# Graph layer on one core: destination ids loaded a block ahead, h stored in five pieces, gathers moved later

## The chip, the cores and the metric

The kernel runs on one core of one Trainium2 chip. The metric is the device time of one launch in microseconds. The kernel before takes 526.62 us (median of 3 runs, 525.44 to 528.91).

## The reference

One message-passing layer on 6250 nodes of 96 features and 206250 edges that are sorted by destination:

```python
h = relu(layernorm(x))
m = h[src] + edge_attr
aggr = segment_sum(m, dst, num_segments=6250)
hidden = relu(aggr @ W1 + b1)
mlp_out = hidden @ W2 + b2
out = x + (1 + eps) * h + mlp_out
```

## The kernel before

The nodes are cut into 49 blocks of 128. The loop of every engine runs over the 45 main blocks b = 0 to 44; the last four blocks (45 to 48) are "gathered" and ride along with four of the main blocks, listed in ATTACHED (14, 24, 34, 42).

**Edge features.** For each block SyncE (SP) loads four groups of 1152 edges: ids of the destinations (`dst`, 4.5 KB a group) and edge rows (`edges`, 432 KB a group), at a start that it reads from the table `e_tab` (`load`, L373 to L378). There are three buffers of each (TURN = 3). VectorE makes one-hot matrices from the ids (`edge_hots`, L762 to L771, one block ahead of use), ScalarE widens them, and TensorE sums the edge rows with 72 matmuls (`sum_edges`, L1083), after which `edges_done` rises. SP waits for `edges_done` of block b - 3 before it loads block b (L406).

**Neighbour features of the main blocks.** A matrix of counts, 128 nodes by all nodes, is built for each block. One "window" of packed keys serves two blocks: GpSimd fetches window q by an indirect DMA (`fetch(q)`, L490), VectorE turns it into keys (`pick(q)`, L680, in its block b = 2q - 2, after its first chunk), TensorE transposes them (`next_keys`, in its block 2q - 2), ScalarE copies them, and VectorE makes four chunks of one-hots per block from them (`chunk`, L599, two operations each). TensorE multiplies the chunks in eight octets (`octet`, L1077); ScalarE evicts each octet (L921); TensorE then multiplies the counts by h (`sum_slots`, L1089), one block later.

**The gathered blocks.** SP loads their sources, edge rows and destination ids (`load_gathered`, L380 to L387, 12 DMAs). GpSimd adds h[src] onto the edge rows by indirect DMAs from h in DRAM (L528, 36 for each of the four, 144 in all). The sums come from the same kind of 72 matmuls. h gets to DRAM by two large stores of SP (L410, L412).

**Tail of a block.** `next_join` adds the two halves of the sums on VectorE (L796), TensorE transposes them (L1094), applies the two layers (L1101, L1106), and VectorE adds the residual (`finish`, L786). The residual x + (1 + eps) h is made on VectorE in pieces (`residual`, L738), one after each block from block 2 on.

**Order.** Each engine's program is written out by hand and runs in order. On SP: blocks 0 to 2 are loaded, then for each b from 3: wait for `edges_done`, load block b, and behind it whatever belongs to that b (stores of h at b = 3, `load_gathered(0)` at b = 5, `load_gathered(1)` at b = 12, the output of block b - 7). On GpSimd: windows 0 to 3 are fetched early (L510, L515). Then it waits for h to be stored and for the rows of `load_gathered(0)`, and only inside the loop over gathered rows that follows are windows 4 and up fetched (L516 to L531):

```python
            fetched = WINS + 1
            fetch(WINS)
            pool.wait_ge(h_stored, 32)
            for j in range(GATHERED):
                k = gathered_buffer(j)
                pool.wait_ge(gather_in[k], (j // 2 + 1) * (2 * 16 * GROUPS))
                for g in range(GROUPS):
                    for t in range(GT):
                        if ((j * GROUPS + g) * GT + t) * FETCH_PER >= (fetched - WINS - 1) * FETCH_EVERY and fetched < MPAIRS:
                            fetch(fetched)
```

The gathers of GpSimd are also held back by `edges_done`, from block ROWS_FROM on.

Of the kernel before, what the change touches and what calls it, by code (L numbers as in the profile page):

```python
# [12 lines left out]
P = 128  # L13
# [8 lines left out]
GROUPS = P // GROUP  # L22
GT = 9
# [10 lines left out]
SLOTS_FIRST = 0  # L34

GATHERED = 4
ATTACHED = (14, 24, 34, 42)
TAIL_CUTS = (8, 18, 34)
FETCH_EVERY = 23
FETCH_PER = 3  # L40
ROWS_FROM = 4
ROWS_EVERY = 13
ROWS_PER = 3
STORE_LAG = 7
KEYS_AFTER = 24
DEVIATION_AT = (15, 24)
RES_FIRST = 36
RES_ROWS = 6


def build(nc, x, src, dst, edge, w1, b1, w2, b2, eps, out):
# [8 lines left out]
    PAIRS = -(-NT // 2)  # L60
    MPAIRS = -(-NM // 2)
    GE = P * GT
    ELAST = E - GE
    GCOLS = PAIRS * 2 * GROUPS
    SPLITS = GCOLS // SPLIT
# [21 lines left out]
    with ExitStack() as ctx:  # L87
# [16 lines left out]
        edge_home = sb("edges", [P, TURN, GROUPS, GT, C])  # L104
        edges = [edge_home[:, k, :, :, :] for k in range(TURN)]
        dst_sb = [sb(f"dst{k}", [P, GROUPS, GT], I32) for k in range(TURN)]
        gather_home = sb("gathered_edges", [P, 2, GROUPS, GT, C])
        gathered = [gather_home[:, k, :, :, :] for k in range(2)]
        gather_dst = [sb(f"gather_dst{k}", [P, GROUPS, GT], I32) for k in range(2)]
        gather_src = [sb(f"gather_src{k}", [P, GROUPS, GT], I32) for k in range(2)]  # L110
        z_home = sb("z", [P, CHUNKS, CHUNK, ZW], F16)
# [10 lines left out]
        keyT = [sb(f"keyT{k}", [P, P], F16) for k in range(2)]  # L122
        win_lo = [win[k][:, :, :].rearrange("p e two -> p (e two)").bitcast(F16).rearrange("p (e four) -> p e four", four=4)[:, :, 2] for k in range(WINS)]

        h_sb = gather_home[:, :, :, :, :].rearrange("p k g t c -> p (k g t c)")[:, 0:NT * C].rearrange("p (t c) -> p t c", c=C)
        packed_lo = adj_home[:, :, :, :].rearrange("p k h n -> p (k h n)")[:, 0:4 * DW].rearrange("p (e four) -> p e four", four=4)[:, :, 2:4]
        packed = adj_home[:, :, :, :].rearrange("p k h n -> p (k h n)").bitcast(I32)[:, 0:2 * DW].rearrange("p (e two) -> p e two", two=2)
        scratch = [gathered[k].rearrange("p g t c -> p (g t c)").bitcast(I32) for k in range(2)]
# [195 lines left out]

        ROWS = [slice(0, HALF), slice(HALF, NT)]
        THIRDS = [slice(0, 16), slice(16, 32), slice(32, NT)]
        RES = [(RES_FIRST, NT)] + [(t, t + RES_ROWS) for t in range(0, RES_FIRST, RES_ROWS)]

        def all_stored(engine):

# [8 lines left out]
            return ATTACHED.index(b) if b in ATTACHED else None  # L339

        def gathered_buffer(j):
            return (j + 1) % 2

        def edge_rows(b):
            return edges[b % TURN]
# [4 lines left out]
        def _(sp):  # L350
# [19 lines left out]
            sp.dma_start(w2_sb[C:C + 1, 0, :], b2.rearrange("(o c) -> o c", o=1)).then_inc(w_in, 16)  # L370
            sp.dma_start(eps_sb[:, :], eps.partition_broadcast(P)).then_inc(w_in, 16)

            def load(b):  # L373
                k = b % TURN
                for g in range(GROUPS):
                    e0 = sp.value_load(e_tab[0:1, b * GROUPS + g:b * GROUPS + g + 1], min_val=0, max_val=ELAST)  # L376
                    sp.dma_start(dst_sb[k][:, g, :], dst[bass.ds(e0, GE)].rearrange("(p t) -> p t", t=GT)).then_inc(ids_in[k], 16)
                    sp.dma_start(edge_rows(b)[:, g, :, :], edge[bass.ds(e0, GE), :].rearrange("(p t) c -> p t c", t=GT)).then_inc(edges_in[k], 16)  # L378

            def load_gathered(j):  # L380
                k = gathered_buffer(j)
                for g in range(GROUPS):
                    at = (NM + j) * GROUPS + g
                    e0 = sp.value_load(e_tab[0:1, at:at + 1], min_val=0, max_val=ELAST)
                    sp.dma_start(gather_src[k][:, g, :], src[bass.ds(e0, GE)].rearrange("(p t) -> p t", t=GT)).then_inc(gather_in[k], 16)
                    sp.dma_start(gathered[k][:, g, :, :], edge[bass.ds(e0, GE), :].rearrange("(p t) c -> p t c", t=GT)).then_inc(gather_in[k], 16)
                    sp.dma_start(gather_dst[k][:, g, :], dst[bass.ds(e0, GE)].rearrange("(p t) -> p t", t=GT)).then_inc(gather_ids_in[k], 16)  # L387

            def store(b):
                rows = min(P, N - b * P)  # L390
# [7 lines left out]
                sp.dma_start(out[b * P:b * P + rows, :], gather_ob[0:rows, :]).then_inc(gather_stored, 16)  # L398

            sp.wait_ge(tab_ready, 1)  # L400
            load(0)
            load(1)
            load(2)
            sp.wait_ge(tab_ready, SPLITS)
            for b in range(TURN, NM):
                sp.wait_ge(edges_done, b - TURN + 1)  # L406
                load(b)
                if b == TURN:
                    sp.wait_ge(h_ready, 1)
                    sp.dma_start(h_dram[0:HALF * P, :].rearrange("(t p) c -> p t c", p=P), h_sb[:, 0:HALF, :]).then_inc(h_stored, 16)  # L410
                    sp.wait_ge(h_ready, 2)
                    sp.dma_start(h_dram[HALF * P:NT * P, :].rearrange("(t p) c -> p t c", p=P), h_sb[:, HALF:NT, :]).then_inc(h_stored, 16)  # L412
                if b == TURN + 2:
                    sp.wait_ge(h_stored, 32)
                    sp.wait_ge(res_ready, 1)
                    load_gathered(0)
                if b == TURN + 2 + len(RES):
                    sp.wait_ge(res_ready, len(RES))
                    load_gathered(1)
                if attached(b - TURN - 1) is not None and attached(b - TURN - 1) + 2 < GATHERED:  # L420
                    j = attached(b - TURN - 1)
                    sp.wait_ge(gather_summed, j + 1)
                    load_gathered(j + 2)
                if b >= STORE_LAG:
                    store(b - STORE_LAG)
                if attached(b - STORE_LAG) is not None:
                    store_gathered(attached(b - STORE_LAG))
# [45 lines left out]
        def _(pool):  # L473
# [39 lines left out]

            fetched = WINS + 1
            fetch(WINS)  # L515
            pool.wait_ge(h_stored, 32)  # L516
            for j in range(GATHERED):
                k = gathered_buffer(j)
                pool.wait_ge(gather_in[k], (j // 2 + 1) * (2 * 16 * GROUPS))
                for g in range(GROUPS):  # L520
                    for t in range(GT):
                        if ((j * GROUPS + g) * GT + t) * FETCH_PER >= (fetched - WINS - 1) * FETCH_EVERY and fetched < MPAIRS:
                            fetch(fetched)
                            fetched += 1
                        i = (j * GROUPS + g) * GT + t
                        if i == 0 or i * ROWS_PER // ROWS_EVERY != (i - 1) * ROWS_PER // ROWS_EVERY:
                            pool.wait_ge(edges_done, ROWS_FROM + i * ROWS_PER // ROWS_EVERY + 1)
                        nc.gpsimd.indirect_dma_start(  # L528
                            out=gathered[k][:, g, t, :], out_offset=None, in_=h_dram,
                            in_offset=bass.IndirectOffsetOnAxis(ap=gather_src[k][:, g, t:t + 1], axis=0),  # L530
                            compute_op=ALU.add).then_inc(gather_done[k], 16)  # L531
# [41 lines left out]
        def _(v):  # L573
# [205 lines left out]

            def finish(b):  # L780
                v.wait_ge(out_done, b + 1)
                if b < RES_FIRST:
                    v.wait_ge(res_ready, 2 + b // RES_ROWS)
                if b >= OBS:
                    v.wait_ge(out_stored[b % OBS], 16 * (b // OBS))
                nc.vector.tensor_tensor(ob[b % OBS][:, :], x_sb[:, b, :], mlp_ps[:, OUT_AT:OUT_AT + C], ALU.add).then_inc(out_ready, 1)  # L786
# [16 lines left out]

            def finish_gathered(j):
                v.wait_ge(gather_out_done, j + 1)
                if j >= 1:
                    v.wait_ge(gather_stored, 16 * j)
                nc.vector.tensor_tensor(gather_ob[:, :], x_sb[:, NM + j, :], mlp_ps[:, GATHERED_OUT_AT:GATHERED_OUT_AT + C], ALU.add).then_inc(gather_out_ready, 1)
# [473 lines left out]
```

## Time and profile before

| what | value |
| --- | --- |
| median of 3 runs | 526.62 us |
| the profiled execution | 524.55 us |
| its span in the profile | 522.7 us |
| TensorE busy | 472.0 us (90%) |
| VectorE busy | 483.4 us (92%) |
| ScalarE busy | 414.9 us (79%) |
| GpSimd busy | 301.6 us (58%) |
| HBM read and written | 102.00 MB, 6.48 MB |
| granted TensorE clock, mean | 0.99 |

Busy time is that of instructions on the engine; a DMA issue is not counted as busy. Times of single instructions below are microseconds from the start of the span.

### The profile page before, as it was taken

The page shows a single profiled execution, that of the slowest core. Times are in us where ns is not written, and L with a number is a line of the kernel's source. Part 1 is how long each engine was busy: PE and PEld are TensorE (multiplying, and loading weights), DVE is VectorE, ACT ScalarE, POOL GpSimd, SP SyncE. Part 2 cuts the span into 40 slices and gives each one's busy share as a digit, 9 for nine tenths or more (in the row PEclk, how much of TensorE's full clock was granted, in tenths as well). Part 3 has the DMA queues.
Part 4 walks back from the last instruction along what each step waited for, and adds up shares of the span by engine and source line. Part 5 has one row for each costly group of instructions (what it writes and reads, how often), then busy time and mean ns, then how long its engine had stood idle before and what let it go on. Part 6 is the DMA issues. An engine that isn't in the chain of part 4 may idle for free.

```text
span 522.7 us, 22553 instructions
## 1 busy us (share of the span) xinstructions
PE 472.0 (90%) x9174; PEld 450.3 (86%) x9174; DVE 483.4 (92%) x727; ACT 414.9 (79%) x637; POOL 301.6 (58%) x188
## 2 busy tenths in 40 slices
PE   0426999699999999999999999999999999999995
PEld 0315989599999999999999999999899999999994
DVE  8999999699999999999999999899999899999870
ACT  1798878478888887888888888888888888887871
POOL 1420000888888888888888888888886881000000
PEclk9999999799999999999999999999999999999998
DMA  8678987988989987999898799998987886765000
GB/s 239 222 220 257 265 247 227 256 196 214 240 224 245 286 226 186 269 273 250 220 223 211 178 234 244 273 252 204 240 202 180 229 219 173 199 199 159 6 9 21
DMA packets 96900, 110.01 MB, mean 210 GB/s; under 512 B 68934, under 2 KB 70586, under 8 KB 96664
## 3 DMA queue, kind: packets, MB, share of 16 engines
q1 hardware_dynamic: 74888, 98.39, 63.4%
q0 software_dynamic: 21904, 10.13, 15.1%
q8 instruction: 74, 1.21, 0.9%
q14 instruction: 34, 0.28, 0.2%
HBM read 102.00 MB, written 6.48 MB: 208 GB/s over the span
## 4 chain that ended last, share of the span: by engine, by line
PE 80%; DVE 9%; issue 4%; ACT 3%; SPq 2%; DMA 1%; DVEq 0%; ACTq 0%
PE agg_ps L1089 32%; PE oct_ps L1077 22%; PE agg_ps L1083 14%; PE key_ps L1101 6%; PE mlp_ps L1106 4%; DVE lo_hot L599 2%; DVE z L599 2%; ACT adj L921 2%; PE key_ps L1094 1%; DVE hot L606 1%; DVE hl L629 1%; SPq L376 1%; DMA dst<-in_dst 1%; DMA gathered_edges<-in_dst 1%; ACT hid L934 1%
## 5 line engine op out<-in xcount | busy, mean ns | idle before, releaser
L921 ACT ACTIVATE adj<-oct_ps 128x784 f16<-128x784 f32 x360 | 300.3, 866 | 76.4 <-PE oct_ps L1077 71.0
L528 POOL DMA_INDIRECT gathered_edges<-h_rows,gather_src x144 | 264.6, 1838 | 47.2 <-issue 42.7
L1089 PE MATMUL agg_ps<-hl,adj 128*128 128x192 f16 x2205 | 233.7, 246 | 1.1 <-issue 0.9
L599 DVE TENSOR_TENSOR lo_hot<-iota_z,key 128x2048 f16<-128x2048 f16 x180 | 218.9, 1216 | 0.0
L1077 PE MATMUL oct_ps<-z,lo_hot 128*128 128x98 f16 x2880 | 191.5, 209 | 13.0 <-DVE lo_hot L599 6.6
L1077 PEld LDWEIGHTS oct_ps<-z,lo_hot 128*128 128x128 f16 x2880 | 165.4, 99 | 15.8 <-issue 8.8
L1089 PEld LDWEIGHTS agg_ps<-hl,adj 128*128 128x128 f16 x2205 | 174.1, 98 | 3.6 <-issue 1.1
L599 DVE TENSOR_TENSOR z<-z_marks,key 128x1568 f16<-128x1568 f16 x180 | 173.8, 966 | 0.1
L1083 PE MATMUL agg_ps<-edges,hot 128*32 128x96 f32 x3240 | 78.9, 253 | 2.3 <-DVE hot L752 2.3
L1083 PEld LDWEIGHTS agg_ps<-edges,hot 128*32 128x32 f32 x3240 | 69.3, 113 | 7.9 <-DVE hot L752 2.6
L490 POOL DMA_INDIRECT win<-packed_keys,row_i x23 | 28.9, 1257 | 67.8 <-DMA gathered_edges<-in_edge_attr 61.2
L984 ACT ACTIVATE hot<-hot 128x1152 f32<-128x1152 f16 x44 | 51.4, 1168 | 0.9 <-PE agg_ps L1083 0.9
L599 DVE TENSOR_TENSOR hot<-iota_z,rel 128x1152 f16<-128x1152 f16 x44 | 33.4, 758 | 1.5
L1101 PE MATMUL key_ps<-aggT,w_sb 96*96 96x128 f32 x180 | 30.4, 291 | 2.4 <-issue 0.8
L796 DVE TENSOR_REDUCE agg<-agg_ps 128x96 f32<-128x192 f32 x45 | 15.9, 354 | 15.2 <-PE agg_ps L1089 15.1
L1101 PEld LDWEIGHTS key_ps<-aggT,w_sb 96*96 96x96 f32 x180 | 21.3, 164 | 9.1 <-ACT key L909 4.0
L934 ACT ACTIVATE hid<-key_ps,b_sb 96x128 f32<-96x128 f32 x90 | 27.3, 356 | 2.2 <-PE mlp_ps L1106 1.5
L1106 PE MATMUL mlp_ps<-w_sb,hid 97*128 97x96 f32 (+1 forms) x180 | 26.9, 272 | 0.7 <-ACT hid L934 0.7
L1106 PEld LDWEIGHTS mlp_ps<-w_sb,hid 97*128 97x128 f32 (+1 forms) x180 | 24.1, 194 | 0.9 <-ACT hid L934 0.9
L930 ACT ACTIVATE aggT<-key_ps 96x128 f32<-96x128 f32 x45 | 12.5, 277 | 8.6 <-PE key_ps L1094 8.6
L957 ACT ACTIVATE gathered_edges<-x_sb,shift,rstd 128x96 f32<-128x96 f32 x49 | 17.9, 452 | 0.6 <-DVE shift L623 0.6
L1094 PE MATMUL key_ps<-ident,agg 128*96 128x128 f32 x45 | 12.6, 279 | 6.3 <-issue 5.5
(145 smaller groups left out, 185.6 us busy)
## 6 DMA issues: line engine op xcount, KB each, us to landing
edges<-in_edge_attr SPq DMA_DIRECT2D x180, 432.0 KB
gathered_edges<-in_edge_attr SPq DMA_DIRECT2D x16, 432.0 KB
dst<-in_dst SPq DMA_DIRECT2D x180, 4.5 KB
gathered_edges<-h_rows,gather_src POOLq DMA_INDIRECT x144
out<-ob SPq DMA_DIRECT2D x45, 48.0 KB
packed_keys<-adj SPq DMA_DIRECT2D x1, 1632.0 KB, 5.9
h_rows<-gathered_edges SPq DMA_DIRECT2D x1, 1200.0 KB, 12.4
h_rows<-gathered_edges SPq DMA_DIRECT2D x1, 1152.0 KB, 8.6
```

Source lines behind the costliest of these rows:

```text
L490: nc.gpsimd.indirect_dma_start(out=to[:, :, :].rearrange("p e two -> p (e two)"), out_offset=None, in_=keys_dram, in_offset=bass.IndirectO ...
L528: nc.gpsimd.indirect_dma_start(out=gathered[k][:, g, t, :], out_offset=None, in_=h_dram, in_offset=bass.IndirectOffsetOnAxis(ap=gather_src ...
L599: return nc.vector.tensor_tensor(out.rearrange("p t (w two) -> p t w two", two=2), marks[0:out.shape[0], 0:width].rearrange("p (o w two) - ...
L921: return nc.scalar.activation(adj[k][:, :, 2 * OCT * o:2 * OCT * (o + 1)].rearrange("p h (t q) -> p t h q", q=2), oct_ps[:, o % 2, :].rear ...
L934: last = nc.scalar.activation(to[0:C, j, :], key_ps[0:C, at + P * j:at + P * (j + 1)], ACT.Relu, bias=b1_sb[:, j:j + 1])
L957: last = nc.scalar.activation(h_sb[:, t, :], x_sb[:, t, :], ACT.Relu, bias=shift[:, t:t + 1], scale=rstd[:, t:t + 1])
L984: nc.scalar.activation(hot[b % 2][:, :, :], hot16[:, :, :], ACT.Copy).then_inc(hot_ready, 1)
L1077: last = nc.tensor.matmul(oct_ps[:, o % 2, P * t:P * t + ZW], lo_hot[o // 2][:, at, :], z[o // 2][:, at, :], start=True, stop=True)
L1083: last = nc.tensor.matmul(sums[GROUP * g:GROUP * (g + 1), :], hots[:, g * GT + t, :], rows[:, g, t, :], start=fresh and t == 0, stop=False ...
L1089: last = nc.tensor.matmul(agg_ps[buf][:, 0:2 * C], adj[buf][:, h, :], hl[:, h, :], start=False, stop=(h == NT - 1), skip_group_check=True)
L1101: last = nc.tensor.matmul(key_ps[0:C, at + P * j:at + P * (j + 1)], w1_sb[:, j, :], turned_sums[:, :], start=True, stop=True)
L1106: last = nc.tensor.matmul(mlp_ps[:, at:at + C], hidden_values[0:C + 1 - j, j, :], w2_sb[0:C + 1 - j, j, :], start=(j == 0), stop=(j == H - 1))
```

## The change

The ids are loaded by a function of their own, one block further ahead than the edge rows; each of the two functions reads the start from the table for itself. The ids of block 3 wait for the first one-hots, those of later blocks for `narrow_ready` (one-hots three blocks back). h lies in rows 36 to 84 of a longer gather buffer instead of rows 0 to 48, and is stored in five pieces of up to ten rows, one behind the loads of each of blocks 3 to 7. `load_gathered(0)` moves from b = 5 to b = 8, `load_gathered(1)` from b = 12 to b = 16. The residual is made in pieces of three rows (16 pieces by the code, where there were 7). The first two gathered blocks ride with blocks 16 and 26 instead of 14 and 24. GpSimd's loop is the same but for its counts: it waits for all five stores of h, its gathers start two blocks later (ROWS_FROM 6), and windows 4 and 5 are due at the loop's first two rows.

```diff
-ATTACHED = (14, 24, 34, 42)
+ATTACHED = (16, 26, 34, 42)
...
-ROWS_FROM = 4
+ROWS_FROM = 6
...
-RES_FIRST = 36
-RES_ROWS = 6
+H_ROWS = 10
+RES_ROWS = 3
...
+    H_PIECES = -(-NT // H_ROWS)
+    GATHER_ROWS = GROUPS * GT
...
-        gather_home = sb("gathered_edges", [P, 2, GROUPS, GT, C])
-        gathered = [gather_home[:, k, :, :, :] for k in range(2)]
+        gather_home = sb("gathered_edges", [P, GATHER_ROWS + NT, C])
+        gathered = [gather_home[:, GATHER_ROWS * k:GATHER_ROWS * (k + 1), :].rearrange("p (g t) c -> p g t c", t=GT) for k in range(2)]
...
+        h_sb = gather_home[:, GATHER_ROWS:GATHER_ROWS + NT, :]
...
-        RES = [(RES_FIRST, NT)] + [(t, t + RES_ROWS) for t in range(0, RES_FIRST, RES_ROWS)]
+        RES_SHARED = GATHER_ROWS // RES_ROWS
+        RES = [(t, t + RES_ROWS) for t in range(0, GATHER_ROWS, RES_ROWS)] + [(NM, NT)] + [(t, min(t + RES_ROWS, NM)) for t in range(GATHER_ROWS, NM, RES_ROWS)]
...
         def gathered_buffer(j):
-            return (j + 1) % 2
+            return j % 2
...
-            def load(b):
+            def load_ids(b):
                 k = b % TURN
                 for g in range(GROUPS):
                     e0 = sp.value_load(e_tab[0:1, b * GROUPS + g:b * GROUPS + g + 1], min_val=0, max_val=ELAST)
                     sp.dma_start(dst_sb[k][:, g, :], dst[bass.ds(e0, GE)].rearrange("(p t) -> p t", t=GT)).then_inc(ids_in[k], 16)
+
+            def load_edges(b):
+                k = b % TURN
+                for g in range(GROUPS):
+                    e0 = sp.value_load(e_tab[0:1, b * GROUPS + g:b * GROUPS + g + 1], min_val=0, max_val=ELAST)
                     sp.dma_start(edge_rows(b)[:, g, :, :], edge[bass.ds(e0, GE), :].rearrange("(p t) c -> p t c", t=GT)).then_inc(edges_in[k], 16)
...
+            def store_h(piece):
+                t0, t1 = H_ROWS * piece, min(H_ROWS * (piece + 1), NT)
+                sp.wait_ge(h_ready, 1 if t1 <= HALF else 2)
+                sp.dma_start(h_dram[t0 * P:t1 * P, :].rearrange("(t p) c -> p t c", p=P), h_sb[:, t0:t1, :]).then_inc(h_stored, 16)
...
-            load(0)
-            load(1)
-            load(2)
+            for b in range(TURN):
+                load_ids(b)
+                load_edges(b)
             sp.wait_ge(tab_ready, SPLITS)
+            sp.wait_ge(gather_hot, 1)
+            load_ids(TURN)
             for b in range(TURN, NM):
+                if b + 1 < NM:
+                    sp.wait_ge(narrow_ready, b - TURN + 1)
+                    load_ids(b + 1)
                 sp.wait_ge(edges_done, b - TURN + 1)
-                load(b)
-                if b == TURN:
-                    sp.wait_ge(h_ready, 1)
-                    sp.dma_start(h_dram[0:HALF * P, :].rearrange("(t p) c -> p t c", p=P), h_sb[:, 0:HALF, :]).then_inc(h_stored, 16)
-                    sp.wait_ge(h_ready, 2)
-                    sp.dma_start(h_dram[HALF * P:NT * P, :].rearrange("(t p) c -> p t c", p=P), h_sb[:, HALF:NT, :]).then_inc(h_stored, 16)
-                if b == TURN + 2:
-                    sp.wait_ge(h_stored, 32)
-                    sp.wait_ge(res_ready, 1)
+                load_edges(b)
+                if TURN <= b < TURN + H_PIECES:
+                    store_h(b - TURN)
+                if b == TURN + 5:
+                    sp.wait_ge(words_ready, 1)
+                    sp.wait_ge(steps_ready, 1)
                     load_gathered(0)
-                if b == TURN + 2 + len(RES):
-                    sp.wait_ge(res_ready, len(RES))
+                if b == TURN + 1 + RES_SHARED:
+                    sp.wait_ge(h_stored, 16 * H_PIECES)
+                    sp.wait_ge(res_ready, RES_SHARED)
                     load_gathered(1)
...
             fetched = WINS + 1
             fetch(WINS)
-            pool.wait_ge(h_stored, 32)
+            pool.wait_ge(h_stored, 16 * H_PIECES)
             for j in range(GATHERED):
                 k = gathered_buffer(j)
                 pool.wait_ge(gather_in[k], (j // 2 + 1) * (2 * 16 * GROUPS))
                 for g in range(GROUPS):
                     for t in range(GT):
-                        if ((j * GROUPS + g) * GT + t) * FETCH_PER >= (fetched - WINS - 1) * FETCH_EVERY and fetched < MPAIRS:
+                        if ((j * GROUPS + g) * GT + t) * FETCH_PER >= (fetched - WINS - 2) * FETCH_EVERY and fetched < MPAIRS:
                             fetch(fetched)
```

The waits of `finish` and `finish_gathered` for `res_ready` are recounted for the new pieces.

## Rows read from the trace of the kernel before

**Rows 1.** The page: busy time, then TensorE and its clock by slices.

```profile
PE 472.0 (90%) x9174; PEld 450.3 (86%) x9174; DVE 483.4 (92%) x727; ACT 414.9 (79%) x637; POOL 301.6 (58%) x188
...
PE   0426999699999999999999999999999999999995
...
PEclk9999999799999999999999999999999999999998
```

**Rows 2.** Timeline of TensorE (start, us, line, operation): edge sums of some blocks.

```profile
64.39 1.69 PE L1083 MATMUL agg_ps<-edges,hot 128*32 128x96 f32 x72
...
85.56 1.69 PE L1083 MATMUL agg_ps<-edges,hot 128*32 128x96 f32 x72
100.26 3.11 PE L1083 MATMUL agg_ps<-edges,hot 128*32 128x96 f32 x72
112.68 1.69 PE L1083 MATMUL agg_ps<-edges,hot 128*32 128x96 f32 x72
122.58 1.69 PE L1083 MATMUL agg_ps<-edges,hot 128*32 128x96 f32 x72
...
152.22 1.69 PE L1083 MATMUL agg_ps<-edges,hot 128*32 128x96 f32 x72
...
182.91 1.69 PE L1083 MATMUL agg_ps<-edges,hot 128*32 128x96 f32 x72
...
225.10 1.69 PE L1083 MATMUL agg_ps<-edges,hot 128*32 128x96 f32 x72
```

**Rows 3.** Timeline of VectorE, blocks 5 and 6; idle time before in brackets.

```profile
98.36 0.23 DVE L766 TENSOR_TENSOR rel<-dst,gbase 128x72 f16<-128x72 int32 x1 [4.29 <-DMA dst<-in_dst]
...
106.52 0.28 DVE L680 TENSOR_SCALAR keyT<-win,base 128x128 f16<-128x128 int32 x1
...
108.74 0.22 DVE L766 TENSOR_TENSOR rel<-dst,gbase 128x72 f16<-128x72 int32 x1
```

**Rows 4.** Stretch 100 to 106: busy by engine, PEclk, DMA share, GB/s.

```profile
100.00:106.00 6.00, 6.00 (x93) 5.49 (x94) 6.00 (x7) 1.40 (x3) 5.09 (x4) 0.52 1.05 273
```

**Rows 5.** Timeline of SyncE's queue: issues of DMAs.

```profile
28.17 0.37 SPq L377 DMA_DIRECT2D dst<-in_dst  x1
...
48.84 0.33 SPq L377 DMA_DIRECT2D dst<-in_dst  x1
49.37 0.33 SPq L378 DMA_DIRECT2D edges<-in_edge_attr  x1
50.44 0.33 SPq L377 DMA_DIRECT2D dst<-in_dst  x1
...
55.84 5.26 SPq L412 DMA_DIRECT2D h_rows<-gathered_edges  x1
62.17 3.48 SPq L377 DMA_DIRECT2D dst<-in_dst  x1
...
83.88 0.33 SPq L385 DMA_DIRECT2D gather_src<-in_src  x1
...
85.94 0.33 SPq L385 DMA_DIRECT2D gather_src<-in_src  x1
86.47 0.33 SPq L386 DMA_DIRECT2D gathered_edges<-in_edge_attr  x1
...
93.40 0.33 SPq L377 DMA_DIRECT2D dst<-in_dst  x1
```

**Rows 6.** Timeline of GpSimd and VectorE: windows 0 and 4.

```profile
23.76 0.99 POOL L490 DMA_INDIRECT win<-packed_keys,row_i  x1 [0.30 <-issue]
...
26.45 0.28 DVE L680 TENSOR_SCALAR keyT<-win,base 128x128 f16<-128x128 int32 x1
...
91.33 3.57 POOL L490 DMA_INDIRECT win<-packed_keys,row_i  x1 [61.23 <-DMA gathered_edges<-in_edge_attr]
```

**Rows 7.** The instructions of line L738: ns min/median/max, start times, forms.

```profile
L738 DVE SCALAR_TENSOR_TENSOR x_sb<-gathered_edges,eps_sb,x_sb x7: 807/809/1510, 68.0 to 135.3; 128x576 f32<-128x576 f32 x6, 128x1248 f32<-128x1248 f32 x1
```

**Rows 8.** The page: costliest groups (busy us, mean ns, idle before).

```profile
L528 POOL DMA_INDIRECT gathered_edges<-h_rows,gather_src x144 | 264.6, 1838 | 47.2 <-issue 42.7
```

More of the change, by code:

```diff
@@ L62, in build @@
     GE = P * GT
+    H_PIECES = -(-NT // H_ROWS)
+    GATHER_ROWS = GROUPS * GT
+    assert NT >= GATHER_ROWS and GATHER_ROWS % RES_ROWS == 0
     ELAST = E - GE
@@ L123, in build @@
         win_lo = [win[k][:, :, :].rearrange("p e two -> p (e two)").bitcast(F16).rearrange("p (e four) -> p e four", four=4)[:, :, 2] for k in range(WINS)]
-        h_sb = gather_home[:, :, :, :, :].rearrange("p k g t c -> p (k g t c)")[:, 0:NT * C].rearrange("p (t c) -> p t c", c=C)
+        h_sb = gather_home[:, GATHER_ROWS:GATHER_ROWS + NT, :]
         packed_lo = adj_home[:, :, :, :].rearrange("p k h n -> p (k h n)")[:, 0:4 * DW].rearrange("p (e four) -> p e four", four=4)[:, :, 2:4]
@@ L326, in build @@
         THIRDS = [slice(0, 16), slice(16, 32), slice(32, NT)]
-        RES = [(RES_FIRST, NT)] + [(t, t + RES_ROWS) for t in range(0, RES_FIRST, RES_ROWS)]
+        RES_SHARED = GATHER_ROWS // RES_ROWS
+        RES = [(t, t + RES_ROWS) for t in range(0, GATHER_ROWS, RES_ROWS)] + [(NM, NT)] + [(t, min(t + RES_ROWS, NM)) for t in range(GATHER_ROWS, NM, RES_ROWS)]
+        assert 2 + RES_SHARED < ATTACHED[0] + 3
         def all_stored(engine):
@@ L781, in finish @@
                 v.wait_ge(out_done, b + 1)
-                if b < RES_FIRST:
-                    v.wait_ge(res_ready, 2 + b // RES_ROWS)
+                v.wait_ge(res_ready, b // RES_ROWS + (1 if b < GATHER_ROWS else 2))
                 if b >= OBS:
@@ L805, in finish_gathered @@
                 v.wait_ge(gather_out_done, j + 1)
+                v.wait_ge(res_ready, RES_SHARED + 1)
                 if j >= 1:
```

## The prediction

> **What bounds the kernel now.** First I read the page: TensorE is busy 90% of the span and its slices stand at 9 almost throughout; the one dip behind the start-up lies in the eighth slice, 91 to 104 us, where the granted clock dips too [rows 1]. Then the timeline of TensorE, as a ruler: call T(b) the start of the edge sums of block b. From T(7) to T(10) a block takes (152.22 - 122.58) / 3 = 9.88 us. T(4) to T(5) takes 14.70 and T(5) to T(6) 12.42, so 7.4 us are lost there [rows 2]. The timeline of VectorE says why: it stood 4.29 us for the ids of block 6, usable at 98.36 [rows 3]. After that idle TensorE ran at 0.52 of its clock, the 1.2 GHz level, from 100 to 106 us [rows 4], and the sums at T(5) took 3.11 us for 1.69 [rows 2]. The ids were late because of SP's queue, which the timeline of its issues shows: a second store of h that blocked it for 5.26 us, an issue behind it of 3.48, and the first gathered load ahead of the ids of block 6, whose last group went out at 93.40 [rows 5]. Last, the timeline of GpSimd: window 4 was fetched at 91.33, after 61.23 us of waiting for the rows of that gathered load [rows 6], and VectorE picked it at 106.52 [rows 3]. That was early enough, by about ten us. The change moves the gathered load, so this row decides.
>
> **Ids ahead.** The ids of block 6 are now issued ahead of the edge rows of block 5 and of every gathered load. The 4.29 us go, and with them the slow clock: two steps of 9.88 in place of 14.70 + 12.42 are 7.4 us. What is late next is window 4.
>
> **The price on SP.** An issue that shares an address read costs 0.53 us (48.84 to 49.37), one with its own read 1.07 (49.37 to 50.44), a gathered group of three 2.06 (83.88 to 85.94) [rows 5]. So ids and rows of a block cost 8 x 1.07 = 8.56 us where a pair cost 1.60, four of them 6.40.
>
> **When window 4 comes.** In GpSimd's program window 4 stays behind the wait for the first gathered rows, and these now follow the loads of block 8. VectorE needs window 4 in its block 6, ahead of its second chunk; without that chunk TensorE has no third octet of block 6. The chain, step by step:
> - SP begins at 28.17 as before [rows 5]. Up to `load_gathered(0)` it issues 24 + 4 + 6 x 8 = 76 DMAs with a read of their own, five stores of h and one store of output: 28.17 + 76 x 1.07 + 6 x 0.53 = 112.7. The last gathered rows follow 3 x 2.06 + 0.53 = 6.7 later, at 119.4.
> - SP is not as quick as its steps. Before, the same steps give 28.17 + 24 x 1.60 + 2 x 0.53 + 6.7 = 74.3 for the last gathered rows, and they were issued at 86.47. Of the 12.1 us, 5.26 + 3.48 - 2 x 0.33 = 8.1 are the two blocked issues, and 4.0 are spread over 61 others, 0.066 each [rows 5]. For 93 issues that is 6.2: 125.6. I take no blocking for the five stores, as each is under half as large as the one of 24 rows ahead of the blocked one; the ends are 0 and 14.3 (6.2 and the whole 8.1 again), so 119.4 to 133.7.
> - SP meets no closed gate on this way: it gets to block 8 at about 104, and that gate opens at about T(5) + 1.7 = 96.
> - The rows landed 86.47 to 91.33 = 4.86 us after the issue [rows 5, 6]: GpSimd wakes at 130.4.
> - Window 4 was issued in 3.57 us [rows 6]; when it landed no row shows. Window 0 took at most 26.45 - 23.76 = 2.69 in all, so at most 1.7 behind its issue of 0.99 [rows 6]. Ends: 2.7 and 3.57 + 1.7 = 5.3. I take 3.57 + 1.5 = 5.1, nearest to the fetch that wakes from the same wait: 135.5.
> - From the pick to the next one-hots of ids are 108.74 - 106.52 = 2.22 us [rows 3], from there to the edge sums 100.26 - 98.36 = 1.90 [rows 2, 3]: T(6) = 139.6.
> - TensorE has then stood far longer than before T(5), and I take the same step behind it, 12.42; a longer idle is not shown, and the ends are 9.88 and, with the loss of 2.54 doubled, 14.96. T(7) = 152.0, against 122.58 [rows 2]: 29.4 us later.
>
> On that fetch, the Trainium skill (DMA: Bandwidth & Descriptors, section Anatomy of one DMA — SWDGE (gpsimd) path) gives a fixed 2.0 us and bytes over 436 GB/s, an estimate by that page of 2.3 us for the 128 KB of a window. Window 0's 2.69 bears that out; window 4's issue alone, 3.57, does not, and the sum by the page would be 551.2.
>
> **What is covered.** Up to T(6) the wait for window 4 hides all else: VectorE, rid of the 4.29 and of 1.9 us of residual, would ask for it at 106.52 - 6.2 = 100.3 and gets it at 135.5. Into these 35 us go the 7.4 gained, edge rows of blocks 3 to 5 that SP's longer program may bring some us late, and the first residual pieces. If that cover were gone, the gains would show: that is the second rival. Residual pieces: 6 rows took 0.809 us and 13 took 1.51, so 1.04 ns per element and 0.21 fixed [rows 7]; three rows 0.51, four 0.61, 16 pieces 8.2 against 6.4 before. Blocks 2 to 5 get shorter ones, blocks 6 to 17 have 12 x 0.51 + 0.1 in place of 3 x 0.81, 3.8 more; VectorE gains 2.5 of it while TensorE runs slow after T(6). I take 0, ends 0 and 1.3. Gathers: 144 x (1.84 + 0.30) = 308 us [rows 8] and 18 windows at 1.3 from T(6) + 1.7 end near 472; block 42 comes no earlier than 139.6 + 36 x 9.88 = 495. The first 36, with 8 windows, are done at 228, and block 16 comes at 152.0 + 9 x 9.88 = 241. The new buffer and the counts of `finish` add no instruction.
>
> **The sum.** 524.55 (the profiled execution, 2.07 under the median of 526.62) + 29.4 = 554.0.
>
> **Rival 1: SP stays late to the end.** After T(6) a round of SP costs 8 x 1.07 + 0.53 + 9 x 0.066 = 9.7 us against 9.88, and each later gathered load 9.0 on top. The margin between the landing of a block's edge rows and their use is 3 x 9.88 - 1.7 - 3.5 - 4.9 = 19.5. Each ride of a gathered block gives back 225.10 - 182.91 - 4 x 9.88 = 2.7 [rows 2]. The backlog is then 9.0 at b = 16, 9.0 - 0.7 - 2.7 + 9.0 = 14.6 at 20, 14.6 - 1.8 - 2.7 + 9.0 = 19.1 at 30: just inside. With a round of 10.0 it is 23 or so, 4 us outside, and grows by 0.1 a block: about 560, up to 566 if the issue of window 4 is late as well. For it speaks how thin the margin is; against it that most issues before took 0.33. Chance 0.18.
>
> **Rival 2: the window is no obstacle, and the kernel is faster.** Its place is `fetch(4)`. If the window lay ready at 100.3, T(4) = 64.39 + 2 x 9.88 = 84.15 and T(7) = 113.8 would give 524.55 - 8.8 = 515.8. The point from which it decides: 100.3 - 5.1 - 4.9 = 90.3 for the last gathered issue. For it speaks that the window had ten us to spare; against it that `load_gathered(0)` stands behind the gate of block 8, which no reading of SP's speed opens before T(5) + 1.7 = 95.7. Chance 0.04.
>
> **Rival 3: SP's issue time is not the limit, only its gate.** Then SP stands at that gate at 95.7, and the edge rows (4.3), gathered rows (6.7), landing (4.9), window (5.1) and the 4.1 to the sums give T(6) = 120.8 and T(7) = 133.2: 535.2. Rows against it: ids and rows of a group took 1.60 us of issue before and take 2.14 now [rows 5]. Chance 0.08. The Trainium skill (DMA: Bandwidth & Descriptors, section Issuing engines are not separate DMA queues) has it that the time to initiate a DMA is usually small against the DMA itself; by that rule this rival is what happens, and here the trace disagrees, since 432 KB at 273 GB/s, the rate of the stretch in [rows 4], are 1.6 us.
>
> **How the numbers follow.** My forecast, SP back to back and window 4 late, holds 0.68, and its own bounds (119.4 to 133.7 for the issue, 2.7 to 5.3 for the window) make it 545.4 to 562.3. Rival 1 holds 0.18, rival 3 0.08, rival 2 0.04, and 0.02 is left. For the clock I go down to 542, and up to 566 for rival 1; rivals 2 and 3 and a little of each end stay outside, under 0.2. A measurement of this kernel can tell about 1%, 5 us, from no change. Faster has rival 2, 0.04; same 0.02; all the rest is slower, 0.94.
>
> **What would show it.** Right: one long idle of VectorE just ahead of the fifth pick, ended by the DMA of a window; GpSimd's fetch some 5 us ahead of it, released by gathered rows; T(6) near 140; SP with no gate between 28 and 125 us; ids no longer waited for; steps of 9.88 from T(7) on. Wrong: a pick of window 4 before 110 us (rival 2), SP waiting for the sums of block 5 (rival 3), or edge sums that wait for edge rows between blocks 31 and 36 (rival 1).

## The result and the profile after

The changed kernel takes 560.59 us (median of 10 runs, 556.08 to 563.63) where the kernel before takes 522.65 beside it: a ratio of 1.0707, 95% interval 1.0666 to 1.0749. The profiled execution took 559.72 us, its span is 557.9. Medians here and below are over all executions of a kernel, while ratios and their intervals leave out those over 1.5% above the fastest of the same kernel, so that a ratio is not always the quotient of two medians.

The page of the changed kernel: busy time, then TensorE and its granted clock by slices.

```profile
PE 473.8 (85%) x9174; PEld 452.4 (81%) x9174; DVE 484.6 (87%) x736; ACT 414.5 (74%) x637; POOL 307.2 (55%) x188
...
PE   1427999400999999999999999999999999998995
...
PEclk9999999855899999999999999999999999999898
```

The work is what it was [rows 1]. What was one weak slice is now a hole: a slice at 4 and two at 0, with a low clock in it and just behind. The timeline of TensorE tells its length: edge sums of blocks 5, 6, 7 and 44, and the octet that ended the wait (columns as in [rows 2]).

```profile
94.65 1.69 PE L1101 MATMUL agg_ps<-edges,hot 128*32 128x96 f32 x72 [0.61 <-DMA edges<-in_edge_attr]
...
138.49 0.83 PE L1095 MATMUL oct_ps<-z,lo_hot 128*128 128x98 f16 x8 [34.51 <-DVE lo_hot L617]
...
140.23 3.11 PE L1101 MATMUL agg_ps<-edges,hot 128*32 128x96 f32 x72
151.90 1.69 PE L1101 MATMUL agg_ps<-edges,hot 128*32 128x96 f32 x72
...
536.63 1.69 PE L1101 MATMUL agg_ps<-edges,hot 128*32 128x96 f32 x72
```

T(7) is 151.90 where it was 122.58 [rows 2]: 29.3 us. T(44) is 536.63, where the timeline of before has it at 501.35: 35.3 us, all of the difference between the two profiled executions (559.72 - 524.55 = 35.2). So 29.3 us arose before block 7, in one wait, and 6.0 behind it. The medians lie 37.9 apart; of the other 2.7 the two traces tell nothing.

The one wait, followed back. VectorE, the fifth pick:

```profile
136.12 0.28 DVE L698 TENSOR_SCALAR keyT<-win,base 128x128 f16<-128x128 int32 x1 [36.48 <-DMA win<-packed_keys,row_i]
```

GpSimd, from the end of its own wait on; the third row is the fetch of window 5:

```profile
133.35 0.95 POOL L508 DMA_INDIRECT win<-packed_keys,row_i  x1 [103.65 <-DMA gathered_edges<-in_edge_attr]
143.64 1.66 POOL L546 DMA_INDIRECT gathered_edges<-h_rows,gather_src  x1 [9.34 <-PE agg_ps L1101]
145.61 3.74 POOL L508 DMA_INDIRECT win<-packed_keys,row_i  x1 [0.30 <-issue]
```

SyncE's queue, the first load, two of the five stores of h, the first and last rows of the first gathered load, and what follows it:

```profile
27.80 3.58 SPq L382 DMA_DIRECT2D dst<-in_dst  x4
...
67.62 1.51 SPq L402 DMA_DIRECT2D h_rows<-gathered_edges  x1
...
78.51 1.16 SPq L402 DMA_DIRECT2D h_rows<-gathered_edges  x1
...
122.13 0.33 SPq L396 DMA_DIRECT2D gathered_edges<-in_edge_attr  x1
...
128.33 0.33 SPq L396 DMA_DIRECT2D gathered_edges<-in_edge_attr  x1
...
129.19 0.42 SPq L407 DMA_DIRECT2D out<-ob  x1
140.09 3.53 SPq L382 DMA_DIRECT2D dst<-in_dst  x4
```

VectorE stood 36.48 us for window 4; GpSimd fetched it as soon as the first gathered rows were in; these were issued at 128.33, at the end of a queue that ran from 27.80 to 129.19 without meeting a closed gate. SP stands still only behind that, until 140.09.

The clock, in the stretches of the hole and behind it (columns as in [rows 4]):

```profile
110.00:139.00 29.00, 0.51 (x7) 0.52 (x8) 2.84 (x5) 0.00 (x0) 0.95 (x1) 0.50 0.60 180
139.00:146.00 7.00, 6.68 (x110) 5.92 (x109) 7.00 (x10) 3.38 (x5) 2.05 (x2) 0.62 0.16 18
146.00:152.00 6.00, 6.00 (x99) 5.85 (x99) 5.60 (x9) 5.32 (x9) 5.39 (x3) 1.00 0.95 310
```

After 34.5 idle microseconds TensorE ran most of the next 7 at the 1.2 GHz level, and at 2.4 GHz from 146 on: no longer than after the shorter idle of before [rows 4].

**The 6.0 us behind block 7.** They stand in a few steps, each with an idle of TensorE that the timeline labels "issue", so that no work and no DMA of the program ended it:

```profile
206.14 0.24 PE L1107 MATMUL agg_ps<-hl,adj 128*128 128x192 f16 x1 [1.11 <-issue]
...
226.13 0.24 PE L1124 MATMUL mlp_ps<-w_sb,hid 96*128 96x96 f32 x1 [0.92 <-issue]
...
433.60 0.35 PE L1095 MATMUL oct_ps<-z,lo_hot 128*128 128x98 f16 x4 [1.14 <-issue]
...
516.49 0.96 PE L1119 MATMUL key_ps<-aggT,w_sb 96*96 96x128 f32 x3 [2.08 <-issue]
```

With one of 0.53 they are 5.8 us, against 2.4 behind T(7) in the kernel before (0.89, 0.72 and 0.78). Behind the 2.08 the granted clock is 0.79 from 516 to 524, and that step, T(42) to T(43), took 13.70 us, against 10.86 for the same step before, which has one of the three. So 3.4 of the 6.0 are idles and some 1.7 the slow clock (13.70 less 9.88 and 2.08). What the idles are is taken up under the experiments.

### The profile page after: what moved, and what is told of

It is laid out like the page before. It is cut to its first block, busy times and chain, and to the rows that moved or that the text cites. A ratio compares the mean times of both kernels' runs of the same rounds, so it can differ in the third digit from the quotient of the medians.

```text
span 557.9 us, 23107 instructions
## 1 busy us (share of the span) xinstructions
PE 473.8 (85%) x9174; PEld 452.4 (81%) x9174; DVE 484.6 (87%) x736; ACT 414.5 (74%) x637; POOL 307.2 (55%) x188
## 3 DMA queue, kind: packets, MB, share of 16 engines
q8 instruction: 74, 1.21, 0.8%
## 4 chain that ended last, share of the span: by engine, by line
PE 70%; SPq 14%; issue 6%; DVE 4%; ACT 3%; DMA 2%; ACTq 0%; DVEq 0%; POOLq 0%
PE agg_ps L1107 27%; PE oct_ps L1095 19%; PE agg_ps L1101 13%; PE key_ps L1119 5%; PE mlp_ps L1124 4%; SPq L381 4%; SPq L382 3%; SPq L387 3%; SPq L388 3%; ACT adj L939 2%; PE key_ps L1112 1%; DVE hot L624 1%; DVE lo_hot L617 1%; DMA gathered_edges<-in_edge_attr 1%; SPq L402 1%
## 5 line engine op out<-in xcount | busy, mean ns | idle before, releaser
L546 POOL DMA_INDIRECT gathered_edges<-h_rows,gather_src x144 | 268.4, 1864 | 52.9 <-issue 43.3
L508 POOL DMA_INDIRECT win<-packed_keys,row_i x23 | 30.8, 1339 | 110.2 <-DMA gathered_edges<-in_edge_attr 103.6
L698 DVE TENSOR_SCALAR keyT<-win,base 128x128 f16<-128x128 int32 x23 | 6.9, 300 | 36.5 <-DMA win<-packed_keys,row_i 36.5
L803 DVE TENSOR_TENSOR ob<-x_sb,mlp_ps 128x96 f32<-128x96 f32 x45 | 11.1, 247 | 6.9 <-PE mlp_ps L1124 6.9
```

The lines of the kernel that those rows point to most:

```text
L508: nc.gpsimd.indirect_dma_start(out=to[:, :, :].rearrange("p e two -> p (e two)"), out_offset=None, in_=keys_dram, in_offset=bass.IndirectO ...
L546: nc.gpsimd.indirect_dma_start(out=gathered[k][:, g, t, :], out_offset=None, in_=h_dram, in_offset=bass.IndirectOffsetOnAxis(ap=gather_src ...
```

## The experiments

The first four change what stands on the way to window 4.

**The gathered load three blocks earlier.** In the changed kernel:

```diff
-                if b == TURN + 5:
+                if b == TURN + 2:
                     sp.wait_ge(words_ready, 1)
```

> The changed kernel with the first gathered load back behind the loads of block 5 instead of block 8. Theory: GpSimd's other wait takes over, that for all five stores of h, of which the last stands behind the loads of block 7: issued near 118, landed near 126, window 4 picked near 129, T(6) near 133 instead of 140.2. About 552, 547 to 556. Rival (the place of the gathered load alone is the cause): T(6) near 105 to 113 as before the change, 520 to 526.

554.94 us, ratio 1.0541 (1.0465 to 1.0618). GpSimd, at the fetch of window 4:

```profile
124.00 0.95 POOL L508 DMA_INDIRECT win<-packed_keys,row_i  x1 [94.15 <-DMA h_rows<-gathered_edges]
```

The wait now ends with the fifth store of h, and T(6) is 130.9, 9.3 us earlier. So the gathered load is the last of two gates; the stores of h, of which one goes out behind each of blocks 3 to 7, are the next.

**One address read for ids and edge rows.** In the changed kernel, `load_ids` reads the four starts and `load_edges` uses them:

```diff
+            starts = {}
...
-                for g in range(GROUPS):
-                    e0 = sp.value_load(e_tab[0:1, b * GROUPS + g:b * GROUPS + g + 1], min_val=0, max_val=ELAST)
+                starts[b] = [sp.value_load(e_tab[0:1, b * GROUPS + g:b * GROUPS + g + 1], min_val=0, max_val=ELAST) for g in range(GROUPS)]
+                for g, e0 in enumerate(starts[b]):
...
+                for g, e0 in enumerate(starts.pop(b)):
```

> The changed kernel, but the start read for the ids of a block is kept for its edge rows, so that four of eight issues a block cost 0.53 instead of 1.07 us. Theory: SP reaches the last rows of the first gathered load 36 x 0.54 = 19.4 us earlier, at 109 instead of 128.3; window 4 and T(6) follow by the same 19.4, T(6) near 121. About 540, 535 to 545. Rival (SP waits at its gates and its issue time is not the limit): T(6) stays near 140 and the time near 560.

543.09 us, ratio 1.0229 (1.0134 to 1.0324). SP's last gathered rows, and TensorE's sums of blocks 6 and 7:

```profile
109.26 0.33 SPq L397 DMA_DIRECT2D gathered_edges<-in_edge_attr  x1
```

```profile
121.25 2.44 PE L1102 MATMUL agg_ps<-edges,hot 128*32 128x96 f32 x72
131.77 1.69 PE L1102 MATMUL agg_ps<-edges,hot 128*32 128x96 f32 x72
```

The issue is 19.1 us earlier (36 reads less at 1.07 - 0.53 = 0.54 are 19.4), and T(6) is 19.0 earlier. Nothing but instructions of SP was taken away, so SP's issue time sets the window. That this T(7) is near the 133.2 of rival 3 is chance: on the way SP stood at one gate only, for 1.9 us, and that for an output. Of the 20.1 us gained at T(7), 5.1 are lost again by T(44), most of them at block 16, whose gathered rows are now waited for (6.42 us).

**A third of the edge rows.** In the changed kernel, the same DMAs move fewer bytes. GpSimd sets the six rows left out to zero once, and TensorE waits for that ahead of block 0 (neither is shown); the sums of this version leave out two thirds of the edges:

```diff
-                    sp.dma_start(edge_rows(b)[:, g, :, :], edge[bass.ds(e0, GE), :].rearrange("(p t) c -> p t c", t=GT)).then_inc(edges_in[k], 16)
+                    sp.dma_start(edge_rows(b)[:, g, 0:3, :], edge[bass.ds(e0, GE), :].rearrange("(p t) c -> p t c", t=GT)[:, 0:3, :]).then_inc(edges_in[k], 16)
```

> The changed kernel that loads only three of the nine edge rows of every partition for the main blocks (the other six are set to zero once), so the sums are of a third of the edge rows; SP issues as many DMAs as the changed kernel. Theory: window 4 is late because of SP's issues and not because of the transfers, so T(6) stays at 134 to 141 against 140.2; the idles of TensorE that are put down to issue (5 of 0.5 us and more, 5.8 us, behind T(7)) shrink if they come from crowded transfers. 546 to 557. Rival (transfers are what holds SP up): T(6) before 130, under 545.

550.32 us, ratio 1.0511 (1.0455 to 1.0568). The page:

```profile
DMA packets 96953, 56.98 MB, mean 104 GB/s; under 512 B 68982, under 2 KB 93674, under 8 KB 96712
```

With 104 GB/s in place of 197 the last gathered rows are issued at 125.84 instead of 128.33 and T(6) is 137.7 instead of 140.2: with two thirds of the edge bytes gone, 2.5 us of the wait go. And behind T(7) no idle labelled "issue" of 0.3 us or more is left; T(7) to T(44) takes 377.7 us, where the changed kernel takes 384.7 and the kernel before 378.8. So, as far as this one execution shows, the late idles come with the crowded transfers.

**Windows 4 and 5 ahead of the wait.** In the changed kernel:

```diff
-            fetched = WINS + 1
-            fetch(WINS)
+            fetched = WINS + 3
+            for q in range(WINS, WINS + 3):
+                fetch(q)
...
-                        if ((j * GROUPS + g) * GT + t) * FETCH_PER >= (fetched - WINS - 2) * FETCH_EVERY and fetched < MPAIRS:
+                        if ((j * GROUPS + g) * GT + t) * FETCH_PER >= (fetched - WINS - 3) * FETCH_EVERY and fetched < MPAIRS:
```

> The changed kernel with only windows 4 and 5 fetched ahead of GpSimd's waits, and windows 6 and up due from the first gathered row, so that no fetch waits for its buffer as in the run with windows 4 to 7. Theory: T(6) near 104.6 and waits for edge rows at blocks 7 to 9 as in that run, T(9) near 146; gathers for block 16 end near 220. Behind that SP has no margin left, so each later gathered load makes edge rows late by some 5 us and slows the clock. About 546, 538 to 553. Rival (window 4 is the whole loss and SP's length costs nothing by itself): 518 to 528.

545.26 us, ratio 1.044 (1.0383 to 1.0497). Edge sums of block 9, and of the gathered block that rides with block 16:

```profile
144.19 3.11 PE L1102 MATMUL agg_ps<-edges,hot 128*32 128x96 f32 x72 [6.44 <-DMA edges<-in_edge_attr]
...
228.65 3.11 PE L1102 MATMUL agg_ps<-gathered_edges,hot 128*32 128x96 f32 x72 [12.34 <-DMA gathered_edges<-h_rows,gather_src]
```

Blocks 4 to 8 now follow at 9.9 to 10.1 us (T(8) = 124.9). Then the queue of SP, which is as slow as ever, shows in two other places: block 9 takes 19.3 us, as its edge rows are behind the gathered load, and block 16 takes 25.9, as the gathers start late. The window was the first of three things that wait for one queue.

**All of windows 4 to 7 ahead.** As the last, with `fetched = WINS + 5`, five fetches ahead, and WINS + 5 in the last line:

> The changed kernel with windows 4 to 7 fetched ahead of GpSimd's waits for h and for the first gathered rows (the later ones due from the loop's first row on). Theory (window 4 behind the gathered load is the loss): the wait of 36.5 us at the fifth pick is gone and T(6) comes near 104 instead of 140.2. What is late next is the first set of gathers, which starts near 133 as before and needs 36 x 2.16 + 5 x 1.4 = 85 us, so block 16 waits until about 221 (245.1 in the changed kernel); SP, which issues back to back, may add up to 12 later. About 543, 537 to 549. Rival (SP's queue is the loss and the window only its sign): edge rows are late in the window's place from block 6 on and the time stays at 556 to 562.

600.06 us, ratio 1.1382 (1.1313 to 1.1452), far from both. T(6) was 104.6 as the theory had it, but my edit made a new wait. GpSimd's waits (total, times, longest):

```profile
POOL win L508 <- PE key_ps L1091: 159.5, 17, 26.5
```

As every later fetch came three windows further ahead than in the changed kernel, it had to wait for a free window buffer, and the gathers behind it came 10 to 20 us late at each of the four rides. So the run bears out what the first wait was, and says nothing of the rest; the run with two windows ahead does.

**Ids ahead, alone.** In the kernel before, `load` is split as in the change and the ids go a block ahead, each with its own read; nothing else is changed:

```diff
             sp.wait_ge(tab_ready, SPLITS)
+            sp.wait_ge(gather_hot, 1)
+            load_ids(TURN)
             for b in range(TURN, NM):
+                if b + 1 < NM:
+                    sp.wait_ge(narrow_ready, b - TURN + 1)
+                    load_ids(b + 1)
                 sp.wait_ge(edges_done, b - TURN + 1)
-                load(b)
+                load_edges(b)
```

> The kernel before with one part of the change alone: ids loaded a block ahead with a read of their own; h in two stores, gathered loads, residual and attached blocks as before. Theory: SP's longer program brings the last rows of the first gathered load from 86.5 to about 103, window 4 is picked near 112 instead of 106.5, the 4.3 us of waiting for ids are gone but a wait of about ten for window 4 takes their place; T(6) near 117 instead of 112.7. About 528, 523 to 533. Rival (loading ids ahead is a gain by itself): the loss of 7.4 us between T(4) and T(6) goes, 513 to 518.

549.3 us, ratio 1.0436 (1.0373 to 1.05), far above what was expected: T(7) comes 8.3 us later than before (130.9) and T(44) 24.9 later (526.2). Three of the six waits of TensorE for edge rows (the first, of block 0, is there with the change too):

```profile
90.99 3.11 PE L1093 MATMUL agg_ps<-edges,hot 128*32 128x96 f32 x72 [5.25 <-DMA edges<-in_edge_attr]
...
195.07 3.11 PE L1093 MATMUL agg_ps<-edges,hot 128*32 128x96 f32 x72 [4.85 <-DMA edges<-in_edge_attr]
...
367.44 3.11 PE L1093 MATMUL agg_ps<-edges,hot 128*32 128x96 f32 x72 [4.71 <-DMA edges<-in_edge_attr]
```

The waits at 195, 261 and 367 stand one behind each later gathered load. This is rival 1's mechanism, in a kernel where no long wait has given SP its margin back: 8 issues of 1.07 us a block leave nothing for a gathered load.

**The same with one read.** As the last, with the starts shared as above:

> The kernel before with the ids loaded a block ahead, but each start read once for ids and edge rows. Theory: with the reads shared, SP's program is hardly longer than before; the wait for ids (4.3 us) and the slow clock behind it go, window 4 comes near 100; the waits for edge rows of blocks 4, 6, 13, 20 and 30 of the run with ids alone are gone. T(7) 114 to 117, about 518, 514 to 523. Rival (it is the order, ids ahead of rows, that makes rows late, and not the second read): the waits for edge rows stay and the time is 535 to 550.

524.9 us, ratio 1.0007 (0.9977 to 1.0038). No wait for edge rows is left behind block 0, so the second read was their cause. T(7) is 117.0, 5.6 us better than before, but most of the gain is gone at block 9 (T(9) = 141.2, where it was 142.3): VectorE's waits show what is late next.

```profile
DVE keyT L691 <- DMA win<-packed_keys,row_i: 3.2, 2, 2.4
```

The longer of the two, at the pick for block 8, sets TensorE to its low level once more (its sums at 129.94 took 3.11 us). So the ids ahead gain nothing measurable while the windows stay in line behind the gathered rows.

**Both cures together.** In the changed kernel: one read, windows 4 and 5 ahead, and the first gathered load at block 7 (`b == TURN + 4`).

> The changed kernel with three edits: starts read once for ids and edge rows; windows 4 and 5 fetched ahead of GpSimd's waits (windows 6 and up due from the first gathered row, one per 7.7 rows); the first gathered load behind the loads of block 7. Theory: SP's round falls to about 7.5 us, so edge rows come in time; window 4 is there when VectorE asks; T(6) near 104, T(7) near 114 against 122.58 before the change; the first gathers start near 106 and end before block 16 near 203. About 517, 513 to 522, faster than the kernel before. Rival (loading ids ahead costs as much as it gives, because transfers crowd between 55 and 105 us): 522 to 532.

525.26 us, ratio 0.9961 (0.9921 to 1.0002). T(7) is 114.0; most of what is lost behind it is lost at block 16, whose step took 19.8 us:

```profile
212.11 3.10 PE L1103 MATMUL agg_ps<-gathered_edges,hot 128*32 128x96 f32 x72 [6.63 <-DMA gathered_edges<-h_rows,gather_src]
```

**And the rides later.** As the last, with

```diff
-ATTACHED = (16, 26, 34, 42)
+ATTACHED = (18, 28, 36, 42)
...
-                        if ((j * GROUPS + g) * GT + t) * FETCH_PER >= (fetched - WINS - 3) * FETCH_EVERY and fetched < MPAIRS:
+                        if ((j * GROUPS + g) * GT + t) * FETCH_PER >= (fetched - WINS - 2) * FETCH_EVERY and fetched < MPAIRS:
```

> The run with shared reads and two windows ahead, with the attached blocks two later (18, 28, 36, 42 in place of 16, 26, 34, 42) and the next window due at the eighth gathered row instead of the first. The theory says that all which that run lost against a plain chain was the wait for gathered rows at block 16 (its step took 19.8 us where the step without a wait takes 11.4, so 8.4 us): with 2 blocks more (about 20 us) the gathers are in time, and the time is 525.3 - 8.4 = 517 us, 513 to 522, with no wait for gathered rows at block 18. A rival says that the gathers come as late wherever they are used, since the queue of gathers stays behind: then the wait moves to block 18 or to one of the later attached blocks, and the time is 523 to 527 us.

520.02 us (12 runs) where the kernel before takes 524.75 (23 runs): ratio 0.9894 (0.9865 to 0.9923). Edge sums of blocks 7 and 44:

```profile
113.36 1.69 PE L1103 MATMUL agg_ps<-edges,hot 128*32 128x96 f32 x72
...
494.02 1.69 PE L1103 MATMUL agg_ps<-edges,hot 128*32 128x96 f32 x72
```

No wait for gathered rows is left at block 18, T(7) is 9.2 us earlier than before [rows 2] and T(44) 7.3. This version is faster than both kernels, than the one before by 1.1% (0.8 to 1.4). The gain over the last run is 0.7% of the time, some 3.5 us, less than the 8.4 of the wait; the traced execution of the last run took 527.96 us, 2.7 above its median, so its wait may be longer than in most. Which of the two edits gave how much no run shows.

**The same with the gathered load at block 8:**

> As the other run of this pair, but the first gathered load goes out one block later, as in the changed kernel itself, behind two stored-and-landed blocks rather than one. The theory: SP's last gathered rows and with them the first gathers come some 10 us later, which two blocks of distance still cover, so the time is the same as the other's, 517 us, 513 to 523. The rival (gathers are behind wherever they are used): 10 us later gathers make a wait of some 5 to 10 us at block 18, 525 to 532 us.

523.41 us, ratio 0.9977 (0.9946 to 1.0009), between what the theory and what the rival gave. GpSimd's first gather starts at 118.62 instead of 106.42, and the step to block 18 took 13.07 us instead of 12.57: the two blocks nearly cover it. What else separates the two is not settled; one part is idles labelled "issue" (3.5 us behind T(7), against 2.5).

**What the idles labelled "issue" are.** Count the matmuls and weight loads that TensorE has done when such an idle begins (the stretch from 0 to it; the counts in brackets are those of PE and PEld). The changed kernel, two of them:

```profile
0.00:225.00 225.00, 153.66 (x2853) 144.78 (x2854) 183.75 (x321) 151.52 (x235) 83.05 (x62) 0.92 0.71 199
...
0.00:515.00 515.00, 438.50 (x8622) 418.98 (x8622) 460.83 (x686) 392.14 (x597) 307.21 (x188) 0.96 0.79 212
```

One in the fastest version, and one with the ids ahead alone:

```profile
0.00:186.30 186.30, 151.69 (x2853) 142.48 (x2854) 182.54 (x320) 151.34 (x235) 83.35 (x62) 1.00 0.83 240
```

```profile
0.00:506.50 506.50, 446.33 (x8622) 426.11 (x8622) 460.70 (x677) 392.13 (x597) 301.42 (x188) 0.97 0.81 216
```

The first of the changed kernel and the one in the fastest version are 39 us apart in time and at the same instruction, and so are the second and the last, 9 us apart. Behind T(7) of the kernel before, the changed one and all experiments but the one with windows 4 to 7 ahead there are 40 idles of 0.3 us and more with this label, and 39 of them begin at a count of (k + 0.75) x 250.8 with a whole k, to within 0.01 of a step; the other is the 2.85 us at 137.46 with windows 4 and 5 ahead. So they belong to places in TensorE's program, every 250.8 matmuls and weight loads, whatever the work there is. The page lists a queue of kind "instruction" with 74 packets of 1.21 MB in all, 16.4 KB each, and 18348 / 74 = 248 matmuls and weight loads for each. Counted with TensorE's 391 other records, most of them for semaphores, the step is 256: at the end of each of the 39 idles 193 or 194 instructions of a group of 256 are done.

The trace also shows when each packet of that queue moved, and this tells what the idles wait for. Each of the 39 ends 1.14 to 1.61 us after a packet of this queue has ended, where the packets behind T(7) start 3 to 17 us apart (some 6 in the middle); the odd one ends 3.24 after. In the changed kernel one packet ended at 506.5, the next went from 514.29 to 515.23, and TensorE, idle from 514.41, went on at 516.49. In the run with the ids ahead alone the packet ended at 506.35; these are the DMA queues from 505.30 to the end of the idle (packets, MB, share of the 16 engines), then the matmul that ended it:

```profile
q8 instruction: 1, 0.02, 2.5%
q1 hardware_dynamic: 17, 0.01, 0.9%
```

```profile
507.64 0.57 PE L1111 MATMUL key_ps<-aggT,w_sb 96*96 96x128 f32 x3 [1.66 <-issue]
```

So TensorE stood for its own code. Both packets took 0.94 us, as most do: they were late because they started late, not because they moved slowly. With a third of the rows a packet had ended 4.7 us (median, behind T(7)) before TensorE began on what comes behind its place, and 3.1 to 3.8 in the other ten profiles. That crowded transfers hold up the start fits this, but it rests on that one execution, and how they would do it no row shows.

## Why the prediction was right, and where it was not

- **The ids are no longer waited for**: right; no wait for them stands in the trace after. That this is worth 7.4 us by itself no run shows: alone, with one read, it was 5.6 at T(7) and nothing at the end.
- **SP back to back, its last gathered rows at 125.6**: right to 2.7 us (128.33), with no gate met. The five stores did not block; the first two took 1.51 and 1.16 us of issue, where I had 0.53, and these 1.6 are part of the miss. The run with one read bears out the price of 0.54 a read.
- **From the issue to GpSimd 4.86 us**: 5.02.
- **The window 5.1 us**: the term that was mis-sized. From fetch to pick were 136.12 - 133.35 = 2.77 us, at the low end. I had chosen the issue of 3.57 as it woke from the same wait; 0.95 was measured. The 3.57 was taken while VectorE was at work, and in the forecast wait VectorE stands still, for this very window: in all runs together ten fetches later than 60 us fell into an idle of VectorE, and they took 0.94 to 1.00. The estimate of 2.3 us by the Trainium skill (DMA: Bandwidth & Descriptors, section Anatomy of one DMA — SWDGE (gpsimd) path) is nearer to the 2.77 than my choice. This miss of 2.3 and SP's of 2.7 cancel, and that is luck: T(6) was 140.23 against 139.6.
- **The step behind the wait 12.42**: 11.67, 0.75 shorter, which takes back the 0.6 by which T(6) was late: T(7) was 151.90 against 152.0. The mechanism is borne out; that the 29.4 came out to 0.1 us is owed to these misses.
- **Steps of 9.88 from T(7) on, nothing added to the sum**: this is the step that failed. I took the rest of the run as before; it grew by 6.0 us in the profiled execution, and the median is 6.6 above the 554.0. The term put at nothing is that of the late idles and the slow clock behind one of them: 1.0 to 5.8 us of such idle in the profiles with full transfers. The changed kernel's is the largest of them; whether it has more of them as a rule stays open, but the medians, 37.9 us apart, do not make the profiled execution an odd one.
- **Rival 1** would have come to the same time by another way, and is out here: behind block 0 the only edge rows waited for are those of block 5, for 0.61 us. The wait for window 4 itself gave SP its margin back, which I had not counted. Where that wait is missing and the second read is left, the mechanism is real: 6.4 us at block 9 with two windows ahead, and 24.9 - 8.3 = 16.6 us behind T(7) with the ids ahead alone.
- **Rival 3** is out, as SP met no gate. The Trainium skill's rule that the time to initiate a DMA is usually small against the DMA (DMA: Bandwidth & Descriptors, section Issuing engines are not separate DMA queues) does not fit this queue, and the measurement decides: leaving out two thirds of the edge bytes gave back 2.5 us of the wait, and half of the reads 19.0.
- **Rival 2**'s T(7) of 113.8 is what the fastest version reaches (113.36), once window 4 is taken from behind the gathered rows. Its 515.8 us is not reached: 520.02, the rest again lost behind block 7.

## What to carry to other kernels

Before a load is moved in a queue, list every engine that waits for it and read on in that engine's program: what stands behind the wait, and belongs to something else, moves with it. Take the price of an instruction from a row in which the other engines do what they will do beside it: the window's fetch was priced beside a busy VectorE and ran beside an idle one. Count a queue in instructions as well as in bytes, and take the address reads with them: here eight issues with a read of their own fill a block's time to the last half microsecond, and sharing the reads gives 19 us back at the point that decides. When the first wait is cured, ask at once which is next in the same queue: here windows, edge rows and gathers came one behind the other, and only a version that cures all three gains.

## What the runs showed of the hardware

TensorE can stand 0.3 to 2.1 us at fixed places of its program, 250.8 matmuls and weight loads apart, when the DMA engines move some 200 GB/s, and did not in the one profile at 104 GB/s. It goes on 1.14 to 1.61 us after a packet of its code has ended. The Trainium skill (Runtime: NRT & Kernel Launch, section Instruction fetch mechanics) has an engine's sequencer fetch its code by a DMA queue of its own in blocks of 16 KiB, mostly hidden; the packets of 16.4 KB agree with the size of the block, and the idles are where it is not hidden. One of them, of 2.08 us, was followed by 0.79 of the clock for 8 us: its step took 13.70 us where the same step took 9.87 with a third of the rows, so that the stop cost 2.08 us in itself and 1.75 behind it.

The issue of a window's fetch on GpSimd took 0.94 to 5.10 us, and what VectorE does goes with it. The ten later than 60 us that fell into an idle of VectorE took 0.94 to 1.00, the one of window 4 with the change among them. The twelve of over 3.7 us, in five of the profiles, all ended 0.11 to 0.19 us after the start of one instruction of VectorE, the one that adds the residual of a block, with an operand in PSUM, behind a row of one-hots without a pause. The fetch of window 5 with the change, from 145.61 to 149.35, ended with this one:

```profile
149.16 0.25 DVE L803 TENSOR_TENSOR ob<-x_sb,mlp_ps 128x96 f32<-128x96 f32 x1
```

Three of the twelve stand in the run with a third of the rows, so the transfers do not decide it. That VectorE holds the issue up fits all of these; no run tests it, and most fetches beside a busy VectorE took 1.0 to 1.7 us.
